# Second attention: a group's preparation one to two units later, and PE's outputs ahead of its side work

**Trace summary.** How to read it: one execution, slowest core, us unless ns; L and a number is a source line. 1 busy time by engine, 2 the same in 40 slices (tenths; PEclk the granted TensorE clock), 3 DMA queues, 4 the chain that set the end, 5 groups by cost and what they waited for, 6 DMA issues and landing times.

```text
span 577.9 us, 10382 instructions
## 1 busy us (share of the span) xinstructions
PE 449.4 (78%) x3466; PEld 351.7 (61%) x3466; DVE 414.3 (72%) x1134; ACT 323.2 (56%) x741; POOL 144.2 (25%) x135
## 2 busy tenths in 40 slices
PE   1579979898589693766885886798688888999696
PEld 1356657566357573544654564565577777787686
DVE  7467857587857888758758847777478898884644
ACT  1567959689352224745954955785444726628320
POOL 5000100001520123122033032110262643533600
PEclk9879989899597997688987977899877999999889
DMA  7502111112000000010111110110000000000001
GB/s 201 180 20 55 39 37 39 32 46 50 6 14 2 1 19 19 19 37 18 39 34 22 33 23 9 27 38 20 0 2 0 1 2 19 1 2 18 2 0 37
DMA packets 24522, 16.80 MB, mean 29 GB/s; under 512 B 4128, under 2 KB 22176, under 8 KB 24352
## 3 DMA queue, kind: packets, MB, share of 16 engines
q1 hardware_dynamic: 24480, 16.26, 11.3%
HBM read 6.82 MB, written 1.05 MB: 14 GB/s over the span
## 4 chain that ended last, share of the span: by engine, by line
PE 45%; DVE 29%; ACT 14%; issue 9%; POOL 2%; ACTq 0%; DVEq 0%; POOLq 0%
PE bank L697 6%; PE bank L899 4%; PE bank L741 3%; PE bank L712 3%; PE bank L726 3%; PE bank L750 3%; PE bank L724 3%; DVE XH L1184 2%; PE bank L685 2%; ACT P L1011 2%; PE bank L684 2%; PE bank L843 2%; ACT KT L999 2%; PE bank L845 2%; DVE TH L1599 2%
## 5 line engine op out<-in xcount | busy, mean ns | idle before, releaser
L1303 DVE TENSOR_REDUCE negm<-bank 128x4 bf16<-128x512 f32 x128 | 87.3, 687 | 19.3 <-PE bank L712 17.5
L1011 ACT ACTIVATE P<-bank 128x512 f32<-128x512 f32 x128 | 77.2, 604 | 24.7 <-PE bank L726 23.6
L712 PE MATMUL bank<-KD,QT 128*128 128x512 f32 x128 | 69.2, 547 | 13.7 <-DVE negm L1303 8.3
L697 PE MATMUL bank<-ident,QK 128*128 128x128 f32 x256 | 42.7, 322 | 38.6 <-DVE QK L1195 23.3
L726 PE MATMUL bank<-QD,KT 128*128 128x512 f32 x128 | 65.0, 508 | 0.0
L697 PEld LDWEIGHTS bank<-ident,QK 128*128 128x128 f32 x256 | 34.9, 166 | 47.1 <-DVE QK L1195 27.0
L724 PE MATMUL bank<-MT,sel 128*128 128x128 bf16 x512 | 54.5, 232 | 0.0
L843 PE MATMUL bank<-wqkv_hi,QK 128*128 128x384 f32 x128 | 49.4, 386 | 2.9 <-DVE wide L1481 2.5
L557 POOL TENSOR_TENSOR rstd<-vpe,mhalf 128x4 f32<-128x4 f32 x16 | 16.2, 1012 | 139.1 <-DVE vpe L1178 139.1
L845 PE MATMUL bank<-wqkv_hi,QK 128*128 128x384 f32 x128 | 46.3, 362 | 0.0
L844 PE MATMUL bank<-wqkv_lo,QK 128*128 128x384 f32 x128 | 46.0, 360 | 0.0
(11 more groups left out here) (198 smaller groups left out, 1055.8 us busy)
## 6 DMA issues: line engine op xcount, KB each, us to landing
QD<-QT SPq DMA_DIRECT2D x128, 64.0 KB, 2.1
CT<-ctx_dram SPq DMA_DIRECT2D x8, 256.0 KB, 3.3
wide<-wqkv_dram SPq DMA_DIRECT2D x1, 1536.0 KB, 6.6
X<-x_dram SPq DMA_DIRECT2D x4, 256.0 KB, 5.4
out_dram<-X SPq DMA_DIRECT2D x4, 256.0 KB, 2.0
wmo<-wmo_dram SPq DMA_DIRECT2D x1, 512.0 KB, 6.9
wkv<-wkv_dram SPq DMA_DIRECT2D x2, 128.0 KB, 3.5
HT<-wg_dram SPq DMA_DIRECT2D x1, 192.0 KB, 5.6
```

What stands on the lines that cost most here:

```text
L697: i = nc.tensor.transpose(bank[SIDE[w]][:, t * S:(t + 1) * S], QK4[:, s, w, 4 * t:4 * t + 4].rearrange("p h a d -> p (h a d)"), ident[:])
L712: nc.tensor.matmul(bank[S_BANK[n % 2]][:], QT[:, s, t, :], KD[:, s % 2, t].rearrange("p j k -> p (j k)"), start=True, stop=True).then_inc( ...
L1011: nc.scalar.activation(P[:, n % PRING, :], bank[ST_BANK[n % 2]][:], ACT.Exp, scale=SCORE_SCALE)\
L1303: V_.tensor_reduce(negm[:, s, 4 * t:4 * t + 4], bank[S_BANK[n % 2]][:].rearrange("p (j k) -> p j k", j=4), AX, ALU.max, negate=True).then_ ...
```

**Timings so far.**

| | before |
|---|---|
| runs | 575.81, 577.86, 578.73 us (median 577.86) |
| profiled execution, its own time | 579.68 us |
| span of its profile | 577.9 us |
| PE busy / DVE busy / ACT busy / POOL busy | 449.4 / 414.3 / 323.2 / 144.2 us |
| mean granted PE clock | 0.892 of full speed |
| chain that ended last | PE 45%, DVE 29%, ACT 14%, issue 9%, POOL 2% |

**Task.**

```python
q = heads(layernorm(x) @ q_w.T + q_b)
k, v = heads(ctx @ kv_w.T + kv_b)
q = rope(head_layernorm(q, qn_w, qn_b)) * 8 ** -0.5
k = head_layernorm(k, kn_w, kn_b)
o = softmax(q @ k.T) @ v          # per head
x = x + merge(o) @ out_w.T + out_b
```

**Change tried.** The second entry of `WHEN` (the second attention) is altered: project and sum begin one unit later, newton, scales and rotation move from unit 5 to 6, the rest of them from 6 and 7 to 7 and 8, the first sequence's high half, low half and turn from 5, 5 and 6 to 7, 7 and 8, with its moves behind them, and `hi`/`lo` of the second sequence from 8 and 9 to 9 and 10. In the last sequence `move3` goes from 17 to 18. On PE, the second attention's output steps of a unit now come ahead of that unit's side work; in the first attention they stay behind it.

```diff
-                {"stats": 0, "var": 0, "xh": 1, "xt": 2, "project": (2, 3, 3, 4), "sum": (3, 3, 4, 4), "newton": 5,
-                 "scale_k": 5, "scale_q": 5, "rope1": 5, "rope2": 5, "hi": (5, 8, 10, 12), "lo": (5, 9, 11, 13), "rest1": 6,
-                 "rest2": 7, "turn": (6, 10, 13, 16), "move_q": (6, 10, 13, 16), "move1": (6, 10, 13, 16), "move2": (7, 11, 14, 17), "move3": (8, 12, 15, 17)})
+                {"stats": 0, "var": 0, "xh": 1, "xt": 2, "project": (3, 4, 4, 5), "sum": (3, 4, 4, 5), "newton": 6,
+                 "scale_k": 6, "scale_q": 6, "rope1": 6, "rope2": 6, "hi": (7, 9, 10, 12), "lo": (7, 10, 11, 13), "rest1": 7,
+                 "rest2": 8, "turn": (8, 10, 13, 16), "move_q": (8, 10, 13, 16), "move1": (8, 10, 13, 16),
+                 "move2": (9, 11, 14, 17), "move3": (9, 12, 15, 18)})
 
         def side_steps(layer, g, prepare):
 
@@ -761,7 +762,7 @@
 
                 def group(g, extra):
                     core(g, step_scores, skip, step_pv, step_o, step_on, step_out, skip,
-                         with_more(side_steps(layer, g, prepare), extra), side_first=True)
+                         with_more(side_steps(layer, g, prepare), extra), side_first=layer == 0)
```

**Effect.** The edit cost 0.57% of the run time.

The changed kernel took 581.49 us (median) against 578.57 us for the kernel before in the same rounds: a ratio of 1.0057, 95% interval 1.0032 to 1.0081. It is slower by about 3.3 us; ratio and interval leave out one far longer, slow run of each kernel (710.04 us before, 988.01 us after). The two profiled executions lie close together (579.08 us and a span of 577.3 us after; 579.68 us and 577.9 us before), because the one after is among the fastest of its runs; so the stages are compared, not the spans.

A forecast was written before the change was run, and what follows sets the result against it. No engine was taken as full for a whole pass; preparation sharing each engine's program order with the units held passes up. 577.9 - 13.5 (three passes) + 2.5 (start) = about 567 us; predicted 567.5 us, range 558 to 577.

The forecast's parts named there:

- The waits named for removal: Passes preparing groups 1 to 3: PE's 2.54 us covered, DVE's 3.98 us mostly, about 2 us off PE's 5.27 us.
- the 2.54 us before the projection: PE's wait before project(0) for the turned tokens' copy, due in the same unit; should be covered, 2.5 us a pass.
- DVE's 3.98 us: DVE's wait for PE's turned output, queued behind the projection; 3.98 us, mostly covered.
- the 5.27 us before the first turn: PE's wait for the low half before turn(0); about 3.5 us of unit work to put in, about 2 us credited.
- 4.5 us a pass, 13.5 us over three passes: Total gain in the passes preparing groups 1 to 3: 2.5 us before project(0) plus 2 us before turn(0), each pass.
- the stretch behind unit 10: From 318 to 338 us, ACT busy 19.14 of 20 us with copies that stay; nothing gained.
- The start: Group 0, few units to hide in: lo(1) behind the first maximum, which needs two copies behind hi(1); costs 2 to 3 us.
- The strongest way to the other side: hi(1) ahead of the second K copies makes ACT wait; 4 to 5 us a pass plus start, near 581 us; slower 0.13.

**Why the prediction was wrong.**

A pass runs the 16 units of one group of sequences and prepares the next group beside them; three passes prepare, and a start prepares group 0. For each sequence ACT writes a high half (`hi`), DVE a low half, PE turns both, and ACT copies the turned K into blocks in two pairs. The main cause of the measured outcome: the new list puts the second pair of the first sequence's K copies into unit 9 on ACT, last before the scores of unit 10 that read them. With those two copies put one unit earlier and all else as changed, the kernel took 566.24 us instead of 581.49 (ratio to the kernel before 0.9806 instead of 1.0057). That placement takes back all that the other half of the change, PE's outputs ahead of its side work, gives: alone, that half took 566.26 us, a ratio of 0.9799. A second, smaller cause is the second sequence's low half, which moved behind the maximum of unit 10: with it one unit earlier as well the kernel took 562.58 us (0.9730).

- **The waits named for removal: right.** The prediction said that the 2.54 us before the projection would be covered, that DVE's 3.98 us would mostly go, and that part of the 5.27 us before the first turn would. In pass 2 they became 0.17 us, none and 3.51 us, and the scores of unit 10 came 22.43 us after the copy of the turned tokens (317.58 less 295.15), 25.24 before.
- **The step that failed: 4.5 us a pass, 13.5 us over three passes.** The sum put the stretch behind unit 10 at nothing, because ACT had been full there (19.14 of 20 us), and put nothing for the late K copies ahead of it. Up to the scores of unit 10 the three passes gained 9.09 us; from there to the next copy of turned tokens (in the last pass, to the next token statistics) they lost 8.03, so that together they gained 1.06 us (129.04 against 130.10). Ahead of unit 10 the missing term is the K copies: with these one unit earlier the scores came 19.96 us after the copy in pass 2, another 2.47 sooner. Behind it the missing term is the low half: pass 2 took 22.55 us there instead of 19.52, still 22.71 with the K copies earlier, and 19.78, for the same 182 matmul records, with the low half earlier too. ACT, which counted as full, was busy 79% of that stretch (17.92 of 22.55 us): the second turn, whose result it copies, came 3.07 us after the scores of unit 10 instead of 1.47.
- **The start: mechanism right, size short.** The prediction put 2 to 3 us on the second sequence's low half, held up by `hi` ahead of two K copies. That low half came 2.70 us later (14.40 us into the start instead of 11.70), but the start cost 3.52 us (32.53 against 29.01). The rest appears at the third turn, which took 1.94 us at a granted clock of 0.50 instead of 1.07 us at 1.00. With the old list for group 0 alone the start was 28.99 us again and the kernel took 577.43 us.
- **The strongest way to the other side was the one that came true in the main, and was given too little.** The prediction named ACT's `hi` ahead of the second K copies, ending near 581 us, and gave slower 13%. The time was 581.49 us. Its reason held for the start, where ACT stood 2.29 us for the rotation. Before `hi` ACT stood 0.70 us in pass 1 and not at all in passes 2 and 3; there the copies were late because they were put into unit 9, behind that unit's exponential and output copy. With the copies ahead of `hi` but still in unit 9 the kernel took 574.00 us (0.9915), so about half of the 15 us is the order and half the unit. That the forecast of 581 us fits so closely is in part luck: the place of the copies cost 3.2 us a pass and not 4 to 5, the low half's price in the passes was not named, and without either cost the three passes gained 17.8 us (112.31 against 130.10) and not 13.5.
- **PE's clock: in no term of the sum, and over the passes no part of the difference from before.** Over the three passes PE was busy 95.49 us after the change, with a granted clock of 0.81, 0.85 and 0.82, and 90.42 us for the same number of matmul records with the copies one unit earlier, at 0.88, 0.88 and 0.90. So 5.07 of the 9.63 us by which those passes differ stand in PE's own busy time, and the rest in its idle time; how much of it lay on the path is not shown. Before the change PE had been busy 95.79 us there, so over the passes PE's busy time does not explain why the change was slower. The Trainium skill says that a monitor watches TensorE's busyness and gates its clock ("TensorE: Matmul & The Clock Gate", section "Terms"). These rows agree in part: with the copies earlier PE's busy share rose together with the clock in passes 1 and 2 (0.74 to 0.76, 0.75 to 0.78), but in pass 3 it was 0.72 and 0.73 while the clock rose from 0.82 to 0.90.

What stays open: how the list does without PE's outputs ahead, which was not run; what the low half put earlier gives without the K copies put earlier; and why PE's outputs ahead alone shorten pass 1 by only 1.24 us but pass 3 by 6.13 us.

**What to carry to other kernels.**

When a step is moved later in lists that several in-order engines share, count for each result how many units lie between its last write and its first reader, and what else its engine does in the last of them; here two copies of 0.58 us each, put into the last unit behind another step, cost about 15 us. Read an engine's full stretch as full only while its inputs arrive as they did: here a low half put behind a maximum made such a stretch 22.55 us long instead of 19.52. And where a change has two halves, time the cheap one alone: PE's order alone was worth 2.0%.

**What the runs showed that was not expected.**

- The visible wait can understate its price. With the copies one unit earlier, PE's waits before unit 10 fell from 3.35, 2.73 and 2.78 us to 0.63, 0.27 and 0.70, by 7.26 us together, and the three passes became 9.63 us shorter; PE's granted clock rose with it, from 0.81, 0.85 and 0.82 to 0.88, 0.88 and 0.90. In pass 2 alone the two agree (2.46 and 2.31 us).
- With the K copies put right, the rest of the new list added nothing that shows to PE's outputs ahead: 566.24 us with both, 566.26 us with the outputs alone. Only with the low half earlier too, at 562.58 us, was it worth something.
- The eight transposes of a turn take 1.97 us in some places and 1.06 to 1.09 us in others; those of the second sequence in pass 2, after and before the change, had a granted clock of 0.50 (1.97 us) and 1.00 (1.09 us), TensorE's two levels of 1.2 and 2.4 GHz. In the changed kernel's pass 2 the second sequence's turn, after waits of 2.73 and 1.34 us, took 1.97 us; in the kernel before the same turn, after waits of 1.63 and 0.44 us, took 1.09 us. That was so in pass 2 alone: in passes 1 and 3 the kernel before, too, took 1.97 us for it.
